# Own places for cross-attention rows, and POOL's state products and sums by channel pairs

## What was changed

The normalised rows of `c` (blocks 0 to 6) and `d` (blocks 0 to 5) go to a place of their own, cd_rows, and the transposed rows of `c` (blocks 0 to 6) to cT; later blocks keep the shared places. The wait of `at` for the last `d` round of the block before is dropped. Each `dbu` and each `add`, one instruction over 4 channel groups (1024 columns), becomes two over 2 groups (512 columns), and every wait on them counts pairs. The table ORDER is new for all five engines; of it only a stretch of DVE's is shown, around the end of block 3's scans. The first `c` waits until the ternary weights are made, since its place is theirs before.

```diff
     "DVE": """
...
-        du/4 S14.1/3 cB/2 S15.0/3 S15.1/3 S0.0/4 S0.1/4 head/3 S1.0/4 xa0/2 y0/3 edge/5 S1.1/4 xa1/2 y1/3 dA/2 hA/3 dB/2
-        conv0/5 d0/2 hB/3 d1/2 zn/4 conv1/5 zn2/4 Lv0/2 S2.0/4 S2.1/4 at0/3 score/3 Lv1/2 gate/4 at1/3 S3.0/4 hm1/3 Lv2/2
-        hmA/3 Lv3/2 u/5 hmB/3 Lv4/2 S3.1/4 h0/3 Lv5/2 bdt/5 Lv6/2 S4.0/4 h1/3 Lv7/2 bdt2/5 S4.1/4 Lv8/2 S5.0/4 S5.1/4 Lv9/2
...
+        cB/2 S14.1/3 du/4 S15.0/3 S15.1/3 S0.0/4 S0.1/4 xa0/2 xa1/2 head/3 dA/2 edge/5 y0/3 S1.0/4 y1/3 dB/2 hA/3 zn/4 hB/3
+        conv0/5 d0/2 d1/2 zn2/4 conv1/5 S1.1/4 S2.0/4 gate/4 at0/3 score/3 S2.1/4 u/5 at1/3 S3.0/4 hm1/3 Lv0/2 hmA/3 bdt/5
+        Lv1/2 hmB/3 Lv2/2 Lv3/2 S3.1/4 sp1/5 bdt2/5 h0/3 Lv4/2 h1/3 Lv5/2 sp2/5 Lv6/2 S4.0/4 S4.1/4 Lv7/2 S5.0/4 S5.1/4
...
@@ -345,6 +371,8 @@
         dbuf = arena[:, 0:1024].rearrange("p (t n) -> p t n", t=NT)
         dh = arena[:, 1024:1536].bitcast(F16).rearrange("p (c n) -> p c n", c=KD)
         dl = arena[:, 1536:2048].bitcast(F16).rearrange("p (c n) -> p c n", c=KD)
+        cT = arena[:, 1024:2048].rearrange("p (c n) -> p c n", c=KD)
+        cd_rows = arena[:, 2048:3072].rearrange("p (t n) -> p t n", t=NT)
         tb = [arena[:, 2048 + i * T:2048 + (i + 1) * T] for i in range(2)]
         pb = [arena[:, 2560 + i * T:2560 + (i + 1) * T] for i in range(3)]
         ph = [arena[:, 3328 + i * P:3328 + (i + 1) * P].bitcast(F16) for i in range(3)]
@@ -365,7 +393,7 @@
             return place[:, 0:cols], place[:, cols:2 * cols]
 
 
-        cT, u2, qk = tT, xin[:, :, 0:T], tmp1
+        u2, qk = xin[:, :, 0:T], tmp1
         qT = qk[:, 0:2, :].rearrange("p a b -> p (a b)")
         kT = qk[:, 2:4, :].rearrange("p a b -> p (a b)")
         gated = a[:, :, :].rearrange("p t n -> p (t n)").rearrange("p (c n) -> p c n", c=KD)
@@ -449,6 +477,12 @@
 
         def down_banks(x, s):
             return DA if (x, s) == SPARE else D
+
+        def rows_of(kind, s):
+            return cd_rows if s < NBLK - (1 if kind[0] == "c" else 2) else dbuf
+
+        def cT_of(s):
+            return cT if s < NBLK - 1 else tT
 
         with nc.Block() as block:
 
@@ -588,17 +622,17 @@
                         transposes(M2, a, n)
                     elif kind == "c":
                         pe.wait_ge(c_ready, s + 1)
-                        transposes(M2, dbuf, n)
+                        transposes(M2, rows_of(kind, s), n)
                     elif kind == "d":
                         pe.wait_ge(d_ready, s + 1)
-                        transposes(M2, dbuf, n)
+                        transposes(M2, rows_of(kind, s), n)
                     elif kind == "xa":
                         for r in range(2):
                             round_read(pe, "c", r, s)
                         for r in range(KD):
                             round_read(pe, "t", r, 2 * b + 1)
                         for c in range(KD):
-                            last = nc.tensor.matmul(M[:, :], cT[:, c, n * P:(n + 1) * P], attnT[:, c, :],
+                            last = nc.tensor.matmul(M[:, :], cT_of(s)[:, c, n * P:(n + 1) * P], attnT[:, c, :],
                                                     start=(c == 0), stop=(c == KD - 1))
                         last.then_inc(misc_ready, 1)
                     elif kind in ("q", "k"):
@@ -792,7 +826,7 @@
                     elif kind == "bc":
                         k = s * DS + n
                         if k >= 3:
-                            act.wait_ge(dbu_ready, k - 2)
+                            act.wait_ge(dbu_ready, 2 * (k - 2))
                             act.wait_ge(hc_ready, 2 * (k - 2))
                         nc.scalar.activation(bcs[k % 3][:, :, :], M2, ACT.Copy).then_inc(misc_free[bank], 1)
                     elif kind == "acc":
@@ -830,11 +864,13 @@
                     elif kind == "hN":
                         normalise("head", s, x1[half], a, a_ready)
                     elif kind == "cN":
-                        normalise("c", s, x1[half], dbuf, c_ready)
+                        normalise("c", s, x1[half], rows_of(kind, s), c_ready)
                     elif kind == "dN":
-                        normalise("d", s, x1[half], dbuf, d_ready)
+                        normalise("d", s, x1[half], rows_of(kind, s), d_ready)
                     elif kind in ("a", "c"):
-                        nc.scalar.activation((cT if kind == "c" else tT)[:, 2 * n:2 * n + 2, :], M2, ACT.Copy)\
+                        if (kind, s) == ("c", 0):
+                            act.wait_ge(tern_done, len(PIECES))
+                        nc.scalar.activation((cT_of(s) if kind == "c" else tT)[:, 2 * n:2 * n + 2, :], M2, ACT.Copy)\
                             .then_inc(misc_free[bank], 1)
                     elif kind == "h":
                         nc.scalar.activation(hh[:, 2 * n:2 * n + 2, :], M2, ACT.Copy).then_inc(h_high, 1)
@@ -940,7 +976,7 @@
                     if kind == "S":
                         k = s * DS + n
                         dve.wait_ge(dA_ready, 2 * k + j + 1)
-                        dve.wait_ge(dbu_ready, k + 1)
+                        dve.wait_ge(dbu_ready, 2 * k + j + 1)
                         for i in range(2):
                             e = 2 * j + i
                             initial = carry[:, e, n:n + 1] if half else 0.0
@@ -1005,7 +1041,7 @@
                     elif kind == "du":
                         dve.wait_ge(delta_ready, s + 1)
                         if s:
-                            dve.wait_ge(dbu_ready, DS * s)
+                            dve.wait_ge(dbu_ready, 2 * DS * s)
                         nc.vector.tensor_tensor(du[:, :, :], delta[s % 2][:, :, :], u2, ALU.mult).then_inc(du_ready, 1)
                     elif (kind, n) == ("zn", 0):
                         dve.wait_ge(zst_loaded, 16 * (b + 1))
@@ -1030,7 +1066,7 @@
                         nc.vector.scalar_tensor_tensor(part, tmp1[:, :, :], 1.0, part, ALU.add, ALU.mult)\
                             .then_inc(gate_ready, 1)
                     elif kind == "head":
-                        dve.wait_ge(acc_done, DS * (s + 1))
+                        dve.wait_ge(acc_done, 2 * DS * (s + 1))
                         dve.wait_ge(gate_ready, s + 1)
                         if s:
                             round_done(dve, "h", 1, s - 1)
@@ -1070,8 +1106,6 @@
                         nc.vector.tensor_scalar(maskf[:, :], mask[:, :], fff[:, 0:1], None, ALU.mult).then_inc(mask_ready, 1)
                     elif kind == "at":
                         round_done(dve, kind, n, s)
-                        if s:
-                            round_done(dve, "d", 1, s - 1)
                         r1 = ln["head"].rs[:, NT + n:NT + n + 1]
                         nc.vector.scalar_tensor_tensor(dbuf[:, n, :], M[:, :], r1, bvo[:, :], ALU.mult, ALU.add)\
                             .then_inc(misc_free[bank], 1)
@@ -1263,21 +1297,25 @@
                         .then_inc(pool_const, 1)
                     pool.wait_ge(pool_const, 5 + j)
                 for kind, n, s in orders["POOL"]:
-                    k = s * DS + n
+                    if kind in ("dbu", "add"):
+                        n, j = n
+                        k = s * DS + n
+                        pair = slice(2 * j, 2 * j + 2)
                     if kind == "dbu":
                         pool.wait_ge(du_ready, s + 1)
                         round_read(pool, "bc", n, s)
                         if k >= 3:
-                            pool.wait_ge(acc_done, k - 2)
-                        b_row = bcs[k % 3][:, 0:1, :].broadcast_to([P, KD, T])
-                        nc.gpsimd.tensor_tensor(dBu[k % 3][:, :, :], du[:, :, :], b_row, ALU.mult).then_inc(dbu_ready, 1)
+                            pool.wait_ge(acc_done, 2 * (k - 3) + j + 1)
+                        b_row = bcs[k % 3][:, 0:1, :].broadcast_to([P, 2, T])
+                        nc.gpsimd.tensor_tensor(dBu[k % 3][:, pair, :], du[:, pair, :], b_row, ALU.mult)\
+                            .then_inc(dbu_ready, 1)
                     elif kind == "add":
-                        pool.wait_ge(hc_ready, 2 * k + 2)
+                        pool.wait_ge(hc_ready, 2 * k + j + 1)
                         if n == 0:
                             pool.wait_ge(acc0_ready, s + 1)
                         if k:
-                            pool.wait_ge(acc_done, k)
-                        nc.gpsimd.tensor_tensor(acc[:, :, :], acc[:, :, :], dBu[k % 3][:, :, :], ALU.add)\
+                            pool.wait_ge(acc_done, 2 * (k - 1) + j + 1)
+                        nc.gpsimd.tensor_tensor(acc[:, pair, :], acc[:, pair, :], dBu[k % 3][:, pair, :], ALU.add)\
                             .then_inc(acc_done, 1)
                     elif kind in ("Fl", "Ll"):
                         c = chunk[kind[0], n, s]
```

(30 more changed lines are left out.)

331 lines of the change are left out of this document (179 added, 152 removed).

## What the kernel has to compute

```python
def step(state, xs):                       # 512 positions, 512 channels, 16 states
    d_t, B_t, C_t, u_t = xs
    dA = jnp.exp(d_t[..., None] * A)
    state = state * dA + (d_t * u_t)[..., None] * B_t[:, None, :]
    y_t = jnp.einsum('ben,bn->be', state, C_t)
    return (state, y_t)
...
x = x + _L0_xattn_ref(ctx_1024, _layernorm(x), ...)    # in_proj, conv, scan, gate by silu(z)
x = x + _L0_ffn_ref(_layernorm(x), ...)                # h = x + rms(x) wv wo; h + silu(h2 wg) * (h2 wu) @ wd; routed rows
x = x + _L1_xattn_ref(_layernorm(x), ctx_1024, ...)    # LN(x) @ softmax(q k^T)^T
x = x + _L1_ffn_ref(_layernorm(x), ...)                # ternary weights, silu(x w1) * (x w3) @ w2
```

## Where the time went without the edit

| | before |
|---|---|
| time, median of 3 (range) | 1415.77 us (1414.74 to 1415.89) |
| the profiled execution: time, span | 1410.48 us, 1408.7 us |
| granted TensorE clock over the span | 0.838 |
| DVE busy | 1170.5 us (83%) |
| PE, ACT, POOL busy | 1008.9, 809.9, 760.7 us |
| DVE busy from 1250 to 1409 us | 57.0 us of 159 |
| DVE waiting for M at L1147 (xa), L1076 (at), from 1242 us on | 14.7, 9.0 us |
| last scan ends | about 1246 us |

### Profiler output for the unedited kernel

The page is one execution under the profiler, slowest core; times in us unless marked ns, Lnnn a source line. Parts: engine busy times, 40 slices in busy tenths (PEclk is TensorE's granted clock), DMA queues, the critical chain, the costliest instruction groups (busy, mean ns, idle before and its releaser), DMA issues. The chain is left out here.

```text
span 1408.7 us, 17591 instructions
## 1 busy us (share of the span) xinstructions
PE 1008.9 (72%) x5789; PEld 665.6 (47%) x5789; DVE 1170.5 (83%) x1975; ACT 809.9 (57%) x1712; POOL 760.7 (54%) x451
## 2 busy tenths in 40 slices
...
DMA packets 20415, 44.31 MB, mean 31 GB/s; under 512 B 2090, under 2 KB 3626, under 8 KB 20324
## 3 DMA queue, kind: packets, MB, share of 16 engines
...
## 5 line engine op out<-in xcount | busy, mean ns | idle before, releaser
L1280 POOL TENSOR_TENSOR acc<-acc,dBu 128x1024 f32<-128x1024 f32 x128 | 312.4, 2441 | 198.1 <-DVE dBu L952 191.5
L1273 POOL TENSOR_TENSOR dBu<-du,bcs 128x1024 f32<-128x1024 f32 x128 | 310.9, 2431 | 129.3 <-DVE du L1009 47.4
L789 ACT ACTIVATE DA<-delta,negA 128x256 f32<-128x256 f32 x512 | 223.2, 468 | 122.2 <-DVE dBu L952 117.6
L1286 POOL TENSOR_TENSOR arena<-arena 128x256 f16<-128x256 f32 (+1 forms) x176 | 126.5, 719 | 244.0 <-ACT arena L867 243.5
L952 DVE TENSOR_TENSOR dBu<-DA,bcs 128x512 f32<-128x512 f32 x256 | 177.1, 692 | 26.7
L947 DVE TENSOR_TENSOR_SCAN DA<-DA,carry,dBu 128x256 f32<-128x256 f32 x256 | 178.1, 741 | 0.8 <-POOL dBu L1273 0.6
L947 DVE TENSOR_TENSOR_SCAN DA<-DA,dBu 128x256 f32<-128x256 f32 x256 | 162.7, 681 | 5.1 <-ACT DA L789 4.3
L1114 DVE SCALAR_TENSOR_TENSOR arena<-arena,GU 128x256 f32<-128x256 f32 (+1 forms) x176 | 72.7, 413 | 69.7 <-ACT arena L861 69.2
L639 PE MATMUL GU<-tT,wg_sb 128*128 128x256 f16 x352 | 97.8, 278 | 12.9 <-DVE arena L1118 6.8
L867 ACT ACTIVATE arena<-arena 128x256 f16<-128x256 f32 (+1 forms) x176 | 71.6, 407 | 54.1 <-DVE arena L1118 53.7
L644 PE MATMUL GU<-arena,w1q 128*128 128x256 f16 (+1 forms) x352 | 86.2, 283 | 19.4 <-DVE arena L1118 16.8
...
## 6 DMA issues: line engine op xcount, KB each, us to landing
...
```

What stands on the lines that cost most here:

```text
L789: last = nc.scalar.activation(dA[j][:, i, :], delta[s % 2][:, e, :], ACT.Exp, scale=negA[:, e * DS + n:e * DS + n + 1])
L1273: nc.gpsimd.tensor_tensor(dBu[k % 3][:, :, :], du[:, :, :], b_row, ALU.mult).then_inc(dbu_ready, 1)
L1280: nc.gpsimd.tensor_tensor(acc[:, :, :], acc[:, :, :], dBu[k % 3][:, :, :], ALU.add)\
L1286: nc.gpsimd.tensor_tensor(pl[c % 3][0:m, :], pb[c % 3][0:m, :], ph[c % 3][0:m, :], ALU.subtract)\
```

## On the chip

Faster: a run takes 0.55% less time than it did.

The changed kernel takes 1408.29 us (median of 5 runs, 1404.18 to 1410.27) beside 1415.77 us of the kernel before: the ratio is 0.9945, with a 95% interval of 0.9927 to 0.9964. The kernel before has two groups of times: of 17 executions measured beside the first four experiments, 6 lie at 1409.5 to 1410.5 us and 11 at 1415.1 to 1417.7 us, so the 7.5 us of the medians is the distance to the upper group.

What follows compares the result with a forecast made beforehand. The prediction took DVE to bound the kernel until about 1246 us, with a dependent tail behind. From 1415.8 us, 16 us off by loosened waits and some 3 us back for POOL gave 1403 us, range 1385 to 1420.

Steps and rivals of the forecast that it cites:

- DVE bounds the kernel ahead of the tail: Until about 1246 us scans, products and feed-forward work queue on DVE, busy 84.66 of 100 us in one stretch.
- Halving POOL's instructions attacks a wait that is not there, and costs 38 us of POOL: Scans waited for POOL only 1.1 us in all; 256 pairs of half instructions add some 38 us to POOL's 761.
- Own places and order loosen the waits for `at`, `xa` and softplus, 48 us ahead of the tail, by a third, 16 us: Ahead of the tail, the next block's norm, transposes and value product run earlier, gaining 16 of 48 us of DVE waits.
- Nothing from the tail: Behind the scans, about 160 us of dependent work; the last blocks keep the shared places, so no gain was expected.
- 3 us back for POOL: POOL's extra time from halved instructions, with little room near 1200 to 1250 us, takes some 3 us off the gain.
- The sum, 13 us: Over the whole kernel, 16 us gained and some 3 us given back make 13 us off 1415.8.

Runs made afterwards that it cites:

- the first four experiments: Kernel before with split alone, 1403.03 us; with split and pair waits, 1418.48; changed kernel with whole instructions, 1503.62; kernel before with four instructions each, 1430.78.

## Looking back

### Why the prediction was right in its direction and wrong in its reasons

**The main cause.** The kernel is faster because POOL's products and sums became half as long. DVE instructions with all their tensors in SBUF and two inputs, or that copy or combine one input with a scalar, are held when they begin while a POOL instruction runs, as a rule to its end, and count as busy meanwhile: a 4-column instruction took 1031 ns on average before and 171 after, and DVE's busy time fell from 1170.5 to 1113.0 us with the same 1975 instructions. With the split alone, in the old order and with the old waits, the kernel took 1403.0 us, 12.1 us less than the kernel before (1415.2 beside it), more than the whole change gives (1408.3, beside 1415.8). The new order with whole instructions took 1503.6 us.

**The waits by pairs take the gain back, and the new order brings most of it again.** With signals and waits by pairs, still in the old order, it took 1418.5 us, 15.4 more than the split alone and no less than before. A product that overwrites a buffer then waits for its own half of an older sum, which is over, and no longer for the half just issued; POOL loses some 30 pauses of about 0.2 us, and single DVE instructions stay shut out over up to six POOL instructions, one of them for 7 us. One number shows it: in a kernel with a signal and a wait of POOL at every half, whose scans and sums waited for whole states and which took 1419.7 us (beside 1417.0 for the kernel before), this one wait was made whole again, and it took 1404.3 (beside 1415.6). The new order with the own places then brought 10.2 us (1418.5 to 1408.3). Along this path the parts are 12.1 us off, 15.4 on and 10.2 off; their shares would differ along another, as the new order with whole instructions shows. The own places on the split alone in the old order changed nothing (1403.7 beside 1403.0), so what they give, they give through the order. How the order gives it was not isolated, and neither the new order without the waits by pairs nor the changed kernel with that one wait made whole was run, so what the waits by pairs cost in the new order is not known; 9 of the pauses and one long hold are left in it. In the traces DVE's busy time falls by another 35 us (1148.3 to 1113.0) while its idle time rises by 27, so it looks like fewer or shorter holds rather than fewer waits.

Point by point:

- "DVE bounds the kernel ahead of the tail": half right. DVE was 83% busy, but that figure contained the holds, and when 57.5 us of busy time went, 55.0 us came back as idle time, 29.0 of it in the feed-forward steps' wait for tanh (69.2 to 98.2 us). Busy time freed on DVE is worth about a tenth to a third here: 40 us with the split alone gave 12, and the whole change's 57.5 gave 7.5.
- "Halving POOL's instructions attacks a wait that is not there, and costs 38 us of POOL": the total was right, 38.4 us, but by luck: an instruction of 512 columns took 1319 ns, not 1290, the products and sums alone grew by 46.9 us (623.3 to 670.2), and with the split alone POOL grew by 58.5. The absence of a wait was right (1.1 us before, 4.7 after). The conclusion, a cost and no gain, is the step that failed, since only waits were searched for what POOL does to DVE and not the length of DVE's instructions. In its place the runs showed holds inside DVE's busy time, worth 12.1 us when they were shortened alone. The trace of before had the sign: with shapes kept apart, the same instruction over 4 columns took from 169 to 2076 ns.
- "Own places and order loosen the waits for `at`, `xa` and softplus, 48 us ahead of the tail, by a third, 16 us": mis-sized. Ahead of 1246 us these went from 17.6, 5.2 and 25.5 to 6.1, 14.1 and 23.1, 5.0 us less in all, while the feed-forward wait grew from 7.7 to 28.3 in the same stretch. Only `at` did as forecast.
- "Nothing from the tail": its length went from 159.1 to 155.5 us in the profiled executions, 3.6 us; the start of the tail did not move forward (1249.6 to 1250.7). The granted TensorE clock does not explain it, 0.94 in the tail before and 0.92 after; what does was not isolated. As the trace of before lies 5 us below its median, this division of the 7.5 us is uncertain.
- "3 us back for POOL": mis-sized, as far as it can be told: POOL's own length was not priced apart from the shorter holds, and what did cost, the lost pauses, cost 15 us in the old order and was not in the prediction. With four instructions instead of two, POOL's extra 142 us did reach the end: 1430.8 us.
- The sum, 13 us, against 7.5 measured: the direction came out by luck, since both the largest gain (the shorter holds) and the largest cost (the lost pauses) were missing from the terms.
